# Down products of an expert layer: fp32 pieces of 128 rows in pairs, in place of split halves

### What does this kernel compute?

```python
# x: 1 x 128 x 256; gate_proj, up_proj: 16 x 256 x 224; down_proj: 16 x 224 x 256, all float32
logits = jnp.einsum('bsh,eh->bse', x, router_w) + expert_bias
scores = jax.nn.softmax(logits, axis=-1)
top_w, top_idx = jax.lax.top_k(scores, 4)
top_w = top_w / jnp.sum(top_w, axis=-1, keepdims=True)
g = jnp.einsum('bsh,khe->bske', x, gate_proj)
u = jnp.einsum('bsh,khe->bske', x, up_proj)
act = jax.nn.silu(g) * u
out = jnp.einsum('bske,keh->bskh', act, down_proj)
sel = jnp.take_along_axis(out, top_idx[..., None], axis=2)
return jnp.sum(sel * top_w[..., None], axis=2)
```

### What does the change do?

The down products become plain fp32 products of activations and weights as they are, with no halves. Two experts have 2 x 224 = 448 rows, four have 896 = 7 x 128: the 16 experts' 3,584 rows are cut into 28 pieces of 128 rows, three pieces for an even pair and four for an odd one. The activations stand behind each other in a ring of eight experts, so that a piece may cross from one expert to the next. TensorE takes gate and up of two experts, then the turn of the pair before, then the down products of the pair before that. GpSimd does nothing more than the norms' powers there. The down weights lie in 128 partitions and not in 112.

```diff
-            pool.wait_ge(t_done, G * KT + 1)
-            pool.wait_ge(ld_dw, 32)
-            for e in range(E):
-                if e >= DS:
-                    pool.wait_ge(dn_done, e - DS + 1)
-                src, hi, lo = (w[:, i, :, :].rearrange("p a d -> p (a d)") for w, i in (
-                    (dww, e), (dw_hi, e % DS), (dw_lo, e % DS)))
-                pool.tensor_scalar(out=hi, in0=src, scalar1=1.0, scalar2=0.0, op0=ALU.mult,
-                                   op1=ALU.add).then_inc(dh_ready, 1)
-                pool.wait_ge(dh_ready, e + 1)
-                pool.tensor_tensor(out=lo, in0=src, in1=hi.bitcast(F32), op=ALU.subtract).then_inc(dl_ready, 1)
-                if e == 1:
-                    rstd_of(pool, 3)
+            rstd_of(pool, 3)
...
+    def chunks(p):
+        q = 2 * p // QUAD * QUAD
+        return range(q * I // P + (2 * p - q) * I // P, q * I // P + (2 * p - q + 2) * I // P)
...
-            down_v = down_proj.rearrange("e (a p) d -> p e a d", p=IH)
-            for a in range(2):
-                sp.dma_start(dww[:, :, a, :], down_v[:, :, a, :]).then_inc(ld_dw, 16)
+            down_v = down_proj.rearrange("e i d -> (e i) d").rearrange("(c p) d -> p c d", p=P)
+            for c0, c1 in ((0, EC // 2), (EC // 2, EC)):
+                sp.dma_start(dww[:, c0:c1, :], down_v[:, c0:c1, :]).then_inc(ld_dw, 16)
...
+            def turn_acts(p):
+                pe.wait_ge(act_ready, 2 * p + 2)
+                if p >= 2:
+                    pe.wait_ge(actT_ready, p - 1)
+                for n, c in enumerate(chunks(p)):
+                    c0 = P * c % (AR * I)
+                    last = nc.tensor.transpose(a_bank[p % 2][:, T * n:T * n + T], acts[:, c0:c0 + P], ident[:, :])
                 last.then_inc(at_done, 1)
...
-            def down(e):
-                pe.wait_ge(al_ready, e + 1)
-                pe.wait_ge(dl_ready, e + 1)
-                for a in range(2):
-                    last = halves_product(d_bank[:, 0:DM], (actT_hi[:, e % 2, a, :], actT_lo[:, e % 2, a, :]),
-                                          (dw_hi[:, e % DS, a, :], dw_lo[:, e % DS, a, :]),
-                                          e == 0 and a == 0, e == E - 1 and a == 1)
+            def down(p):
+                pe.wait_ge(actT_ready, p + 1)
+                if p == 0:
+                    pe.wait_ge(ld_dw, 32)
+                for n, c in enumerate(chunks(p)):
+                    last = nc.tensor.matmul(d_bank[:, 0:DM], actT[:, p % 2, n, :], dww[:, c, :],
+                                            start=(c == 0), stop=(c == EC - 1))
                 last.then_inc(dn_done, 1)
...
-            for e in range(E + TL + 1):
-                if e < E:
-                    gate_up(e)
-                if TL <= e < E + TL:
-                    turn_acts(e - TL)
-                if e > TL:
-                    down(e - TL - 1)
+            for e in range(E):
+                gate_up(e)
+                if e % 2 == 1 and e >= 2 * PL + 1:
+                    turn_acts(e // 2 - PL)
+                if e % 2 == 1 and e >= 2 * PL + 3:
+                    down(e // 2 - PL - 1)
+            for p in range(E // 2 - PL, E // 2):
+                turn_acts(p)
+                down(p - 1)
+            down(E // 2 - 1)
...
+            def copy_acts(p):
+                act.wait_ge(at_done, p + 1)
+                if p >= 2:
+                    act.wait_ge(dn_done, p - 1)
+                n = len(chunks(p))
+                nc.scalar.activation(flat(actT[:, p % 2, 0:n, :]), a_bank[p % 2][:, 0:n * T],
+                                     ACT.Copy).then_inc(actT_ready, 1)
+            for e in range(E):
+                if e % 2 == 0 and e >= 2 * PL + 2:
+                    copy_acts(e // 2 - PL - 1)
...
-                    nc.vector.tensor_tensor(out=flat(actT_lo[:, i % 2, :, :]), in0=a_bank[i % 2][0:IH, 0:2 * T],
-                                            in1=flat(actT_hi[:, i % 2, :, :]).bitcast(F32),
-                                            op=ALU.subtract).then_inc(al_ready, 1)
```

More of the change, by code:

```diff
@@ L46, in perceiver_layer @@
     E, I = gate_proj.shape[0], gate_proj.shape[2]
-    IH = I // 2
     DA = DM // P
@@ L51, in perceiver_layer @@
     PT = 3
-    WS, DS = 5, 3
+    WS = 5
     EW = 2
     LL = 2
-    TL = 2
-    AD = 3
+    AR = 8
+    QUAD = 4
+    PL = 1
+    EC = E * I // P
     GU = 4
@@ L128, in perceiver_layer @@
                  for n, ((lo, hi), kb) in enumerate(zip(EXPERTS, (129, 48, 96)))]
-    dww = at("dww", [IH, E, 2, DM], 64)
+    dww = at("dww", [P, EC, DM], 64)
     y1 = at("y1", [T, DM], 1)
@@ L145, in perceiver_layer @@
     silu_g = at("silu_g", [T, 2, I], 160)
-    acts = at("acts", [T, AD, I], 8)
+    acts = at("acts", [T, AR * I], 117)
     xmT_hi = at("xmT_hi", [P, DA, T], 43, F32R)
     xmT_lo = at("xmT_lo", [P, DA, T], 44, F32R)
-    actT_hi = at("actT_hi", [IH, 2, 2, T], 45, F32R)
-    actT_lo = at("actT_lo", [IH, 2, 2, T], 32, F32R)
+    actT = at("actT", [P, 2, 4, T], 124)
     GU_AT = (16, 23, 164, 171, 178)
@@ L153, in perceiver_layer @@
     gu_lo = [at(f"gu_lo{i}", [P, DA, 2 * I], kb + 3.5, F32R) for i, kb in enumerate(GU_AT)]
-    dw_hi = at("dw_hi", [IH, DS, 2, DM], 117, F32R)
-    dw_lo = at("dw_lo", [IH, DS, 2, DM], 123, F32R)
     x3 = at("x3", [T, DM], 162)
@@ L270, in perceiver_layer @@
     vo_done, voT_ready, y_done, y_added = map(sem, ("vo_done", "voT_ready", "y_done", "y_added"))
-    xT_out_a, xT_out_v, s1_ready, xh_ready, xl_ready, gh_ready, gl_ready, ah_ready, al_ready, dh_ready, dl_ready = map(sem, (
-        "xT_out_a", "xT_out_v", "s1_ready", "xh_ready", "xl_ready", "gh_ready", "gl_ready", "ah_ready", "al_ready",
-        "dh_ready", "dl_ready"))
+    xT_out_a, xT_out_v, s1_ready, xh_ready, xl_ready, gh_ready, gl_ready, actT_ready = map(sem, (
+        "xT_out_a", "xT_out_v", "s1_ready", "xh_ready", "xl_ready", "gh_ready", "gl_ready", "actT_ready"))
     xT_turned, pr_done, clip_done, sig_done, oo_ready, ooT_done, ooT_ready, mo_done = map(sem, (
@@ L774, in gate_up @@
                 last.then_inc(gu_done, 1)
[L776 to L779, removed]
-                for a in range(2):
-                    last = nc.tensor.transpose(a_bank[e % 2][0:IH, T * a:T * a + T], acts[:, e % AD, IH * a:IH * a + IH],
-                                               ident[:, :])
-                last.then_inc(at_done, 1)
-            def down(e):
-                pe.wait_ge(al_ready, e + 1)
-                pe.wait_ge(dl_ready, e + 1)
-                for a in range(2):
-                    last = halves_product(d_bank[:, 0:DM], (actT_hi[:, e % 2, a, :], actT_lo[:, e % 2, a, :]),
-                                          (dw_hi[:, e % DS, a, :], dw_lo[:, e % DS, a, :]),
-                                          e == 0 and a == 0, e == E - 1 and a == 1)
-                last.then_inc(dn_done, 1)
@@ L988, in _ @@
             nc.scalar.preload_act_table(ACT.Silu)
[L989 to L1001, removed]
+            def copy_acts(p):
[8 more added lines that the diff above has]
+                    copy_acts(e // 2 - PL - 1)
+                act.wait_ge(gu_done, e + 1)
+                if e >= 2:
+                    act.wait_ge(act_ready, e - 1)
+                nc.scalar.activation(silu_g[:, e % 2, :], gu_bank[e % GU][:, 0:I], ACT.Silu).then_inc(silu_done, 1)
                 if e + WS < E:
                     gate_up_high(e + WS)
+            for p in range(E // 2 - PL - 1, E // 2):
+                copy_acts(p)
         @block.vector
@@ L1279, in _ @@
                                                 op0=ALU.is_lt, op1=ALU.mult))
[L1280 to L1283, removed]
-                    nc.vector.tensor_tensor(out=flat(actT_lo[:, i % 2, :, :]), in0=a_bank[i % 2][0:IH, 0:2 * T],
-                                            in1=flat(actT_hi[:, i % 2, :, :]).bitcast(F32),
-                                            op=ALU.subtract).then_inc(al_ready, 1)
[L1287 to L1293, removed]
+            for e in range(E):
+                dve.wait_ge(silu_done, e + 1)
+                if e >= AR:
+                    dve.wait_ge(at_done, (e - AR) // 2 + 1 + (e % QUAD == 1))
+                nc.vector.scalar_tensor_tensor(out=acts[:, e % AR * I:(e % AR + 1) * I], in0=silu_g[:, e % 2, :],
+                                               scalar=top[:, e:e + 1], in1=gu_bank[e % GU][:, I:2 * I],
+                                               op0=ALU.mult, op1=ALU.mult).then_inc(act_ready, 1)
                 if e == LL:
@@ L1298, in _ @@
                     gate_up_low(e - LL + WS)
-            dve.wait_ge(dn_done, E)
+            dve.wait_ge(dn_done, E // 2)
             nc.vector.scalar_tensor_tensor(out=x3[:, :], in0=d_bank[:, 0:DM], scalar=lstat[:, 3:4], in1=x2[:, :],
```

### Where does the old version spend its time?

The page is one execution under the profiler, slowest core; times in us unless marked ns, Lnnn a source line. Parts: engine busy times, 40 slices in busy tenths (PEclk is TensorE's granted clock), DMA queues, the critical chain, the costliest instruction groups (busy, mean ns, idle before and its releaser), DMA issues.

```text
span 264.0 us, 4265 instructions
## 1 busy us (share of the span) xinstructions
PE 249.3 (94%) x1315; PEld 203.0 (77%) x1315; DVE 188.7 (71%) x501; ACT 163.1 (62%) x497; POOL 78.5 (30%) x141
## 2 busy tenths in 40 slices
PE   6999999999999999999999999999998799997783
PEld 5766868788888888888888888888885549977673
DVE  0875776888887777768859786676587966996731
ACT  3676987578877666675626766475577348764230
POOL 3720372340133000260000000000002631999993
PEclk9999999999999999999999999999999999999996
DMA  6999201644761341344441440399998000000000
GB/s 204 393 376 352 54 0 58 268 160 164 253 220 27 140 164 22 139 160 161 118 178 67 161 159 4 116 379 328 261 278 309 4 0 0 1 4 0 0 2 20
DMA packets 21351, 37.66 MB, mean 143 GB/s; under 512 B 2369, under 2 KB 17745, under 8 KB 18897
## 3 DMA queue, kind: packets, MB, share of 16 engines
q1 hardware_dynamic: 21184, 37.13, 42.0%
q10 hardware_dynamic: 144, 0.26, 0.3%
HBM read 37.12 MB, written 0.26 MB: 142 GB/s over the span
## 4 chain that ended last, share of the span: by engine, by line
PE 73%; POOL 17%; DVE 4%; issue 3%; DMA 1%; ACT 1%; POOLq 1%; DVEq 0%; ACTq 0%
PE bank L613 11%; PE bank L508 11%; PE bank L510 10%; PE bank L509 10%; POOL dw_lo L471 7%; PE bank L633 6%; PE bank L631 6%; PE bank L632 6%; POOL dw_hi L468 5%; PE bank L550 3%; PE bank L672 2%; PE bank L490 2%; DMA ctx_sb<-in_ctx 1%; PE bank L660 1%; PE bank L761 1%
## 5 line engine op out<-in xcount | busy, mean ns | idle before, releaser
L911 ACT ACTIVATE pT_hi<-bank 128x512 fp32r<-128x512 f32 x63 | 37.2, 596 | 38.6 <-PE bank L613 38.6
L1165 DVE TENSOR_TENSOR pT_lo<-bank,pT_hi 128x512 fp32r<-128x512 f32 x63 | 43.4, 690 | 24.0 <-ACT pT_hi L911 23.2
L1121 DVE CUSTOM_DVE_ANT_0 prob<-bank,rbc 128x512 f32<-128x512 f32 x64 | 43.1, 684 | 1.6
L930 ACT ACTIVATE bank<-bank 128x128 f32<-128x128 f32 x128 | 34.1, 268 | 13.6 <-PE bank L510 13.2
L613 PE MATMUL bank<-ident,prob 128*128 128x128 f32 x256 | 38.4, 272 | 0.0
L613 PEld LDWEIGHTS bank<-ident,prob 128*128 128x128 f32 x256 | 31.5, 140 | 8.2 <-DVE pT_lo L1165 0.5
L1104 DVE BATCH_NORM_STATS2 bn<-bank 128x6 f32<-128x128 f32 x128 | 28.5, 284 | 12.1 <-PE bank L510 12.0
L631 PE MATMUL bank<-pT_hi,ctx_hi 128*128 128x512 f32 (+1 forms) x65 | 30.5, 470 | 0.0
L863 ACT ACTIVATE prob<-prob,nmax 128x2048 f32<-128x2048 f32 x15 | 30.0, 1999 | 0.0
L322 POOL TENSOR_TENSOR rstd<-mv,mhalf 128x1 f32<-128x1 f32 x4 | 2.2, 556 | 91.6 <-DVE mv L1027 91.6
L508 PE MATMUL bank<-wk_hi,ctxT_hi 128*128 128x512 f32 x64 | 28.1, 439 | 0.0
(11 more groups left out here) (178 smaller groups left out, 490.3 us busy)
## 6 DMA issues: line engine op xcount, KB each, us to landing
rbc<-rk_rows SPq DMA_DIRECT2D x16, 1024.0 KB, 4.7
dww<-in_L_ffn_down_proj SPq DMA_DIRECT2D x2, 1792.0 KB, 17.1
guw<-in_L_ffn_gate_proj SPq DMA_DIRECT2D x4, 672.0 KB, 6.6
guw<-in_L_ffn_up_proj SPq DMA_DIRECT2D x4, 672.0 KB, 8.0
wq_sb<-in_L_xattn_Wq SPq DMA_DIRECT2D x1, 2048.0 KB, 10.6
wo<-in_L_xattn_Wo SPq DMA_DIRECT2D x1, 2048.0 KB, 18.0
ctx_sb<-in_ctx SPq DMA_DIRECT2D x4, 256.0 KB, 4.5
wv<-in_L_xattn_Wv SPq DMA_DIRECT2D x1, 1024.0 KB, 12.5
```

What stands on the lines that cost most here:

```text
L911: nc.scalar.activation(pT_hi[:, m % PT, :], t_bank[m % 2][:, :], ACT.Copy).then_inc(hi_done, 1)
L930: last = nc.scalar.activation(kj, kj, ACT.Square, accum_out=ssq[:, g, j, t:t + 1])
L1121: nc.vector.tensor_tensor_reduce(out=prob[g % 2][:, j, c0], in0=s_bank[n % 3][:, :], in1=rbc[h % 2][:, c0], scale=1.0, scalar=-3.0e38, op0 ...
L1165: nc.vector.tensor_tensor(out=pT_lo[:, m % PT, :], in0=t_bank[m % 2][:, :], in1=pT_hi[:, m % PT, :].bitcast(F32), op=ALU.subtract).then_in ...
```

### How long did it take before?

| | |
|---|---|
| median of 3 runs | 265.67 us (265.67 to 265.78) |
| profiled execution, its own time | 265.74 us |
| its span | 264.0 us |
| TensorE (PE) busy | 249.3 us, 94% |
| VectorE (DVE) busy | 188.7 us, 71% |
| ScalarE (ACT) busy | 163.1 us, 62% |
| GpSimd (POOL) busy | 78.5 us, 30% |
| granted TensorE clock, mean | 0.992 |

### Did it help?

New time over old: 0.9656, so faster.

The kernel after takes 256.99 us as a median, against 265.73 us for the kernel before on the same chip: a ratio of 0.9656, with a 95% interval from 0.9622 to 0.969. The profiled execution took 256.97 us.

The account below looks back on a forecast made before the run. It took GpSimd's split of the down weights to bound the experts. Without it, 218.2 + 16 x 1.36 + 12.0 + 1.1 us ends the last product at 253.1 us, against 261.3 us: gain 8.2 us, so 257.5 us, range 256.0 to 260.0 us.

Parts of the forecast that it names:

- the fp32 pieces would cost TensorE about as much as the halves: Experts' down products: 28 fp32 pieces at 0.43 us cost 12.0 us, against 16 x 0.79 = 12.6 us before.
- ended the last product at 253.1 us: End of the experts on TensorE: 218.2 + 16 x 1.36 + 12.0 = 252.0 us, plus 1.1 us; before, about 261.3 us.
- The start of the gate products: Start of TensorE's work on the experts: first gate product at 218.23 us, taken from the kernel before.
- The stage itself: TensorE's experts from first gate product to last product: 16 x 1.36 + 12.0 us plus 1.1 us, 34.9 us.
- 1.1 us was an estimate for changes of product kind and edges: Experts on TensorE: 1.1 us added for product-kind changes, first pairs, last pair's turn and copy, less four turns.
- The 1.36 us for one expert's gate, up and two turns: TensorE's work per expert ahead of its down products, read from 224.39 to 225.75 us, counted 16 times.
- the 0.79 us of the old down products: Six down products of one expert on TensorE before, 0.79 us, replaced in the sum by fp32 pieces.
- the four turns that fell away: TensorE's turns in the experts: four fewer after the change, deducted within the 1.1 us estimate.
- a little on the good side: Early pairs, where gu_lo follows two experts behind: VectorE may be quicker without GpSimd beside it; no size given.
- mostly waits: Experts before: TensorE could start one every 2.15 us but was said to wait mostly for GpSimd's split.
- The feared way to the other side: Experts' stage: lower granted clock throughout doubles each 0.43 us piece; down products alone bring some 270 us; held unlikely.

### Why was the prediction right?

**The main cause.** TensorE waited for GpSimd's split of the down weights into halves, and the change takes that wait away. The stretch of the experts, from the first gate product to the last addition, fell from 43.13 to 35.27 us. In a kernel changed from the one before only so that GpSimd split the first three experts' weights and the other thirteen experts used those halves again (their own down weights are left out), TensorE never waited for a later split: the stretch was 35.50 us, and the kernel took 258.08 us against 265.62 us. That is 7.63 of the 7.86 us, with the three products of halves and the old order of work still in place. Read from the starts on TensorE's timeline before, the eight waits add up to about 7.6 us, an estimate from the distance between a first down product and what ran ahead of it, less the 0.14 or 0.12 us where nothing is waited for. After the last of them the last expert's six down products took 1.62 us at a granted clock of 0.53 (259.6 to 261.4 us), and those of the expert before 0.94 us at 1.00: 0.7 us more, which went with the waits. Together this is 0.4 us more than was gained; where the kernel after spends that again was not taken apart.

**The prediction said that the fp32 pieces would cost TensorE about as much as the halves (12.0 against 12.6 us): right in the total.** It took 0.43 us for a product of 256 columns from the fp32 products of the layer before, and 0.43 us was measured. There was a little luck in it: the 3.40 us that it read for eight products are 15 of their 16 records and the end of the last one's pipeline, and the two errors nearly cancel. Four experts take 8.66 us, 2.165 us each; before it was 2.15 us where nothing was waited for. The gain is not in the arithmetic.

**The prediction ended the last product at 253.1 us: measured 252.6 us (249.37 + 3.19).** Two terms were off, on opposite sides, so the sum came out closer than its parts. The start of the gate products was taken over from before, 218.2 us, and was 217.3 us. The stage itself was put at 34.9 us, of which 1.1 us was an estimate for changes of product kind and edges, and takes 35.2 us to the end of the last product; 1.5 us would have been needed. The change of kind is not what it went to. The chain of the kernel after, with three turns, four pieces (eight records) and the gate product behind them (start, duration):

```profile
229.68 0.33 PE bank L772 x3
230.00 1.73 PE bank L780 x8
231.73 0.20 PE bank L751
```

A turn costs 0.11 us, a piece 0.43 us, and the gate product behind the pieces 0.20 us like the others. What was short was the turns' length. The 1.36 us for one expert's gate, up and two turns was read up to the start of its first down product, and that product started 0.20 us ahead of the next one (225.75 and 225.95 us), where the others are 0.12 us apart. So about 0.08 us of each expert's turns stood in the 0.79 us of the old down products, which the sum took out: 1.3 us for 16 experts, against 0.4 us for the four turns that fell away. The rest of the 1.5 us was not taken apart.

**The prediction named VectorE's relief from GpSimd as "a little on the good side", expected it among the early pairs of experts, and did not put it into the sum.** This is the step that was too small, and it was in the wrong place: the relief was worth 0.77 us, all of it ahead of the experts. GpSimd split the first experts' weights while VectorE did the gated projection. VectorE's timeline there, before:

```profile
205.18 1.64 DVE L1153 TENSOR_TENSOR gu_lo<-guw,gu_hi 128x896 fp32r<-128x896 f32 x1
...
207.86 1.07 DVE L1229 TENSOR_TENSOR gg<-zc,sg 128x256 f32<-128x256 f32 x1
```

and after:

```profile
205.04 1.08 DVE L1150 TENSOR_TENSOR gu_lo<-guw,gu_hi 128x896 fp32r<-128x896 f32 x1
...
207.72 0.41 DVE L1226 TENSOR_TENSOR gg<-zc,sg 128x256 f32<-128x256 f32 x1
```

From the first product of the gated projection to the first gate product it was 12.71 us in every kernel in which GpSimd splits there (the kernel before; the one with three experts split; the kernel after with the split put back but unused; the kernel before with gu_lo left out for the later experts), and 11.94 and 11.96 us in the two in which it does not (the kernel after; fp32 products of single experts).

**What the prediction did not see: why GpSimd was too slow.** It took the split's time as the bound without asking what made it long. Alone a split takes 1.95 us, less than TensorE's 2.15 us for an expert. It came every 2.7 us on average (13 splits from 224.64 to 259.55 us): the eight that ran while VectorE still had gu_lo to do, its subtraction for the lo half of the gate and up weights, took 3.14 us each, the last five 1.95 us each. With the whole split kept and waited for, but gu_lo left out for experts 5 to 15 (which use older low halves again), the kernel took 258.49 us and the experts 35.54 us; with gu_lo kept and the split cut to three experts, 258.08 us. With both kept and the split not waited for (put back into the kernel after, unused), the experts took 35.26 us: their holding each other up costs nothing there by itself. Neither job was too long; the two together were. The prediction's "mostly waits" was also too strong: TensorE waited for eight of the sixteen experts' splits. The Trainium skill bears on the pair on the page "SBUF — State Buffer", section "Who interferes with whom": it says that a VectorE instruction with two inputs in SBUF contends with a GpSimd instruction that reads SBUF, and one of them is blocked as a whole. By that rule gu_lo, which reads two SBUF tiles, and the split should take turns, and the traces agree: dw_lo took 2.29 us beside a gu_lo of 1.08 us, and 1.27 to 1.29 us by itself. The page also says that whichever issues second is the one to wait; there the trace is not clear, since the dw_lo that was held starts 0.05 us ahead of the gu_lo in the records (229.58 and 229.63 us).

**The feared way to the other side, a granted clock at its lower level through the whole stage, did not come.** It is 1.00 in the whole stage after (218 to 252.5 us).

**The smaller part.** The pairs and the pieces of 128 rows are worth about 2 us against fp32 products of one expert at a time with 112 rows: that kernel took 259.14 us, and its experts 37.23 us and not 35.27. They are not what removed the wait: with halves and single experts, 35.50 us was reached as well. They keep the fp32 form from costing more than the halves did. Pairs and 128 rows were not tried apart.

### What carries over to other kernels?

When an engine off TensorE bounds a stage, compare its shortest and its usual duration for the same instruction before calling the job too long. Where the usual one is longer and an instruction of another engine runs beside it, look for the two holding each other up, and leave out either of them as a trial: in this kernel leaving out either freed the stage. Price what replaces it from the same form elsewhere in the trace, and put into the sum, too, the earlier stages in which the removed work ran beside something critical.

### What did the runs show of the hardware?

GpSimd and VectorE held each other up, one until the other was about done: GpSimd's subtraction (dw_lo) went from 1.27 to 2.29 us, its rounding (dw_hi) from 0.62 to 1.46 us, VectorE's subtraction (gu_lo) from 1.08 to 2.05 us, and even a short elementwise product of 256 columns on VectorE from 0.41 to 1.07 us. An fp32 product of 128 rows and 256 columns cost 0.43 us, somewhat more than three products of halves with 112 rows (0.36 us, as these start 0.12 us apart). And in the kernel before the granted clock was 0.63 in the last stretch (258.24 to 264 us), after TensorE had stood idle for 0.77 and 0.99 us ahead of the last two experts' down products; its last down products started 0.21 us apart and not 0.12. Single idle times of 1.38 and 1.37 us earlier in the stage had left it at 1.00, so no run here shows which idle time brings it down. The kernel after has no idle time of that length in the experts, and its clock stays at 1.00.
